# When eight blocks' queries are stored, read back and first used: an order of transfers, a table of twenty-four units, and the order of the features

## The chip, the core and the metric

The kernel runs on one core of a Trainium2 chip. The metric is the device time of one execution in microseconds (us). TensorE multiplies matrices, VectorE and ScalarE work element by element, GpSimd does the same more slowly, and SyncE only issues transfers. Each engine takes its instructions in order and meets the others through semaphores. A transfer issued by SyncE joins SyncE's own queue on the core's sixteen DMA engines.

## The reference

Four stages work on x of 4 x 1024 tokens with 256 features. Stages one and three are attention with 16 heads of 16 features over a context of 154 tokens; stage two is a mixture of 8 experts with the top 2 chosen; stage four is a feed-forward layer with quantised inputs and weights. Cut to what matters here:

```
def attention_0(query, key, value, mask, w_q, b_q, ...):      # stage one
    Q = (query @ w_q.T + b_q) -> heads                        # 4 x 16 x 1024 x 16
    K = (key @ w_k.T + b_k) -> heads;  V likewise             # 4 x 16 x 154 x 16
    scores = where(mask == 0, -1e30, Q K^T / sqrt(16))
    return softmax(scores) V -> features, @ w_o.T + b_o
def attention_1(q, k, v, mask, wo_w, wo_b):                   # stage three: no q, k, v weights
    return relu(softmax(q k^T + mask) v @ wo_w.T + wo_b)
x = x + attention_0(layernorm(x), ctx, ctx, mask0, ...)
x = x + experts(layernorm(x))
x = x + attention_1(layernorm(x), ctx, ctx, mask1, ...)
x = x + feed_forward(layernorm(x))
```

## The kernel before

**Blocks and passes.** The 4096 tokens are eight blocks of 512. Attention needs each row's maximum ahead of the exponential, so a block is gone through twice. The **first pass** multiplies queries with keys into PSUM (`pass1`, L825), and VectorE adds the mask and takes the maximum (`maxima`, L1118). It is cut into 24 units: units 0 to 19 hold three heads of a 128-token tile, units 20 to 23 the sixteenth head alone, so a block has 64 products and 64 maxima. Two PSUM banks take turns, so TensorE may be two units ahead of VectorE. The **second pass** computes the scores again, transposed, with the maxima as extra rows, and ScalarE takes the exponential.

**The prologue.** Before the main loop over blocks starts, each of the two attentions prepares the queries of all eight blocks. For block n: ScalarE normalises four tiles (`normalise`, L392); TensorE turns them (`turn`, L403); in the first attention ScalarE copies them out (`context`, L412) and TensorE multiplies with wq (`project`, L422); ScalarE rounds the product to bf16 (`first_part`, L436, or L439 in the second attention); VectorE takes the remainder (`remainder`, L447 or L451); ScalarE rounds that (`second_part`, L456); GpSimd takes what is left (`third_part`, L463). The three parts lie in a buffer of two slots, so `first_part(n)` waits until block n-2 has been stored. SyncE stores a block to `query_parts` in DRAM in six transfers of 128 KB (`store`, L371: three parts by two halves m of the features), and block 0 and block 1 are read back into `QS` in three transfers, 1.5 MB a block (`load_first_queries`, L595). Later blocks are read back in the main loop (`load_queries`, L601).

**Who stands behind whom.** The order of SyncE's transfers is written out by hand. A wait on SyncE holds back all transfers behind it, and `q_wait_stored(e, 0)` stands ahead of block 0's load. In each step n of the prologue ScalarE's order is: `context(n+1)`, `second_part(n-1)`, `normalise(n+2)`, `first_part(n)`. TensorE's is: `turn(n+1)`, units, `project(n,0)`, units, `project(n,1)`, units. VectorE's is: `remainder(n-1)`, the values, then the units' maxima of step n. Block 0's 24 units are spread over the steps by the table `AMONG`, two at each of the three places of a step; `project_values` takes places in steps 2 and 3 and shares the units' banks. GpSimd's is: `third_part(n)`, and in steps 0 and 4 of the first attention also the conversion of a block's first mask (`convert1`, L733), which waits for that mask's transfer. After step 7 come the last remainder, the negated maxima (`cut_max`), six units of block 1, and the main loop.

**The layout.** On chip the 128 features of a half stand with the head outside and the feature of the head inside (partition 16h + d). In DRAM the order is `(block, part, d, head, token)`, which the read back needs. Each partition row of a store is 1 KB.

## Time and profile before

| | us |
|---|---|
| median of three runs | 1445.88 |
| lowest and highest | 1440.35, 1447.37 |
| the profiled execution | 1441.78 |
| its span, which the trace covers | 1440.0 |
| first attention: prologue, main loop | 0 to about 108, to about 330 |
| experts | to about 821 |
| second attention: prologue, main loop | to about 923, to about 1183 |
| feed-forward | to 1440 |

The stages' limits are read from the profile's line of stages: the first exponential of each main loop starts at 108.26 and 923.71 us. Times in rows count from the start of the span. Busy times of different engines overlap and don't add up to the span. A timeline row gives the start, the length, engine, line, output and inputs, the count of instructions merged into it, and in brackets how long the engine had been idle and what ended that. PEclk is the granted TensorE clock, 1.00 for 2.4 GHz and 0.50 for 1.2 GHz.

### The profile page before, as it was taken

To read this page: it belongs to the slowest core of one execution; us is meant where nothing else is said; L and a number is where in the kernel's file an instruction comes from. 1 tells how busy PE (TensorE), PEld (TensorE's weight loads), DVE (VectorE), ACT (ScalarE), POOL (GpSimd) and SP (SyncE) were. 2 spreads that over 40 slices of the span, in tenths; PEclk is the share of its full clock that TensorE was granted. 3 is DMA by queue.
4 is the path that set the end of the run, shared out by engine and by line. 5 is a ranking of instruction groups with operands and counts; after the bars stand their busy time and mean duration, and the time that the engine had idled before them with its cause. 6 is when DMAs were issued, how large, how long until landed. Compare 5 with 4: busy or idle time off the path is not lost. (4 is left out here: it accounts for less than half of the span.)

```text
span 1440.0 us, 26150 instructions
## 1 busy us (share of the span) xinstructions
PE 1235.9 (86%) x7165; PEld 893.8 (62%) x7189; DVE 976.1 (68%) x3671; ACT 723.0 (50%) x1313; POOL 528.2 (37%) x546
## 2 busy tenths in 40 slices
PE   5759999998339999999999632699999959999998
PEld 3324555544338888888888421345555549999997
DVE  6468888825864555555555263788887279999995
ACT  4447887864702332333232252588888733434342
POOL 5345345320234455554444421314443313232322
PEclk9979999998779999999999755699999989999998
DMA  7754665108522333333233367434431000000000
GB/s 221 151 169 114 170 168 115 47 3 274 201 67 45 51 51 51 48 50 49 51 51 51 74 159 177 112 89 110 99 92 38 2 1 16 19 16 19 17 18 19
DMA packets 101579, 117.78 MB, mean 82 GB/s; under 512 B 23492, under 2 KB 85868, under 8 KB 101100
## 3 DMA queue, kind: packets, MB, share of 16 engines
q1 hardware_dynamic: 84480, 96.07, 24.7%
q0 software_dynamic: 13824, 18.88, 8.0%
q10 hardware_dynamic: 3180, 1.68, 0.6%
q8 instruction: 45, 0.74, 0.2%
q14 instruction: 50, 0.41, 0.1%
HBM read 78.42 MB, written 37.39 MB: 80 GB/s over the span
## 5 line engine op out<-in xcount | busy, mean ns | idle before, releaser
L1118 DVE CUSTOM_DVE_ANT_0 a_PS<-a_PS,a_raw 128x154 f32<-128x154 f32 x1024 | 292.0, 351 | 70.7 <-PE a_PS L825 69.0
L1085 ACT ACTIVATE a_E<-a_PS 128x512 f32<-128x512 f32 x320 | 188.8, 592 | 47.7 <-PE a_PS L860 23.3
L825 PEld LDWEIGHTS a_PS<-a_K,a_QS 96*128 96x128 bf16 x1024 | 83.9, 102 | 151.2 <-DVE a_rmax L1118 85.4
L1763 POOL DMA_INDIRECT acc_dram<-e_y,e_row_out x72 | 114.3, 1587 | 171.0 <-DVE e_y L1887 161.6
L825 PE MATMUL a_PS<-a_K,a_QS 96*128 96x154 bf16 x1024 | 141.0, 245 | 27.4 <-DVE a_rmax L1118 25.7
L1118 DVE DVE_READ_ACCUMULATOR2_ANT a_rmax<- 128x1 f32 x1024 | 145.2, 142 | 0.0
L1824 PE MATMUL e_yp<-m_W,e_hidT 128*128 x576 | 136.4, 380 | 0.8 <-ACT e_hidT L1859 0.8
L1824 PEld LDWEIGHTS e_yp<-m_W,e_hidT 128*128 128x128 f32 x576 | 104.0, 190 | 12.3 <-issue 1.2
L1805 PE MATMUL e_h<-m_W1high,e_xgT 128*128 x288 | 109.8, 422 | 1.0 <-DVE e_xgT L1873 1.0
L1859 ACT ACTIVATE e_hidT<-e_ht 128x512 f32<-128x512 f32 x72 | 43.1, 598 | 129.0 <-PE e_ht L1815 129.0
L1805 PE MATMUL e_h<-m_W2high,e_xgT 128*128 x288 | 102.7, 398 | 2.7 <-DVE m_W2low L1867 2.7
L1919 DVE TENSOR_TENSOR e_hid<-e_h,e_act 128x512 f32<-128x512 f32 x72 | 49.8, 692 | 76.2 <-PE e_h L1805 73.5
L864 PE MATMUL a_PS<-a_QS,a_K 99*128 99x512 bf16 x256 | 99.3, 388 | 2.1 <-issue 1.2
L770 POOL TENSOR_TENSOR a_o<-a_o,a_bo 128x256 f32<-128x256 f32 x56 | 40.7, 727 | 159.7 <-ACT a_o L1021 159.1
L2247 PE MATMUL f_yp<-wd,f_hqT 128*128 128x256 f32 (+1 forms) x576 | 86.2, 299 | 4.5 <-DVE f_hqT L2145 4.1
L2247 PEld LDWEIGHTS f_yp<-wd,f_hqT 128*128 128x128 f32 (+1 forms) x576 | 75.2, 195 | 18.2 <-DVE f_hqT L2145 13.7
L1754 POOL DMA_INDIRECT e_xg<-xn_dram,e_row_in x72 | 71.1, 988 | 39.2 <-DVE e_row_in L1880 13.7
L2185 POOL TENSOR_TENSOR f_xq<-f_v,f_scale 128x256 f32<-128x256 f32 x32 | 19.9, 621 | 167.8 <-issue 163.4
L1887 DVE TENSOR_SCALAR e_y<-e_yp,m_gate_of 128x256 f32<-128x256 f32 x72 | 34.8, 484 | 68.0 <-PE e_yp L1824 68.0
L1847 ACT ACTIVATE e_xgT<-e_xt 128x256 fp32r<-128x256 f32 x72 | 27.7, 385 | 105.5 <-PE e_xt L1792 105.5
L463 POOL TENSOR_TENSOR a_parts<-a_rest,a_parts 128x1024 bf16<-128x1024 f32 x16 | 34.0, 2123 | 118.1 <-ACT a_parts L456 118.1
L2213 PE MATMUL f_gate<-wgu,f_xqT 128*128 128x352 f32 x384 | 74.2, 343 | 1.4 <-DVE f_xqT L2140 1.4
(282 smaller groups left out, 2873.9 us busy)
## 6 DMA issues: line engine op xcount, KB each, us to landing
query_parts<-a_parts SPq DMA_DIRECT2D x96, 128.0 KB
a_QS<-query_parts SPq DMA_DIRECT2D x48, 192.0 KB, 3.0
a_QS<-query_parts SPq DMA_DIRECT2D x48, 128.0 KB, 3.1
a_raw<-in_mask SPq DMA_DIRECT2D x14, 308.0 KB, 4.1
X<-in_x SPq DMA_DIRECT2D x4, 1024.0 KB, 11.3
W<-in_w1T SPq DMA_DIRECT2D x8, 512.0 KB, 5.7
acc_dram<-X SPq DMA_DIRECT2D x1, 4096.0 KB, 14.6
m_W<-in_w2T SPq DMA_DIRECT2D x8, 512.0 KB, 10.5
```

The costliest lines, as they stand in the source:

```text
L825: mm = e.matmul(S1[:, v % 2, i * SK:(i + 1) * SK], QS[0:ROWS, k, h, t * P:(t + 1) * P], K[0:ROWS, b % 2, h, :], start=(i == 0), stop=True, ...
L864: mm = e.matmul(bank, K[0:ROWS + 3, n // 2 % 2, 4 * g + j, 0:KM], QS[0:ROWS + 3, k, 4 * g + j, :], start=False, stop=True, skip_group_chec ...
L1085: e.activation(E[:, g % 2, j + 1, :], S2[:, G % 3, :], ACT.Exp).then_inc(exp_done, 1)
L1118: mx = e.tensor_tensor_reduce(s, s, M1[:, k, t, :], 1.0, -3e38, ALU.add, ALU.max, rmax[:, k, t, h:h + 1])
L1754: e.indirect_dma_start(out=xg[:, k, :], out_offset=None, in_=xn_dram, in_offset=bass.IndirectOffsetOnAxis(ap=row_in[:, k, :], axis=0)).the ...
L1763: e.indirect_dma_start(out=acc_dram, out_offset=bass.IndirectOffsetOnAxis(ap=row_out[:, k, :], axis=0), in_=y[:, k, :], in_offset=None, co ...
L1805: mm = e.matmul(h[:, k, :], xgT[:, k, xi, c, :], W[wi][:, bass.ds(x, 1), c, :].rearrange("p e f -> p (e f)"), start=(c == 0 and i == 0), s ...
L1824: mm = e.matmul(yp[:, 0:D], hidT[:, k, c, :], W3[:, bass.ds(x, 1), c, :].rearrange("p e f -> p (e f)"), start=(c == 0), stop=(c == FC - 1))
L1859: e.activation(hidT[:, k].rearrange("p c t -> p (c t)"), ht[:], ACT.Copy).then_inc(hidT_ready, 1)
L1919: e.tensor_tensor(hid[:, k, :], h2[:, k, :], act[:, k, :], ALU.mult).then_inc(hid_ready, 1)
L2213: mm = e.matmul(ps[:, a, 0:HALF], xqT[:, t % 2, xi, c, :], wgu[:, wi, c, first + a * HALF:first + (a + 1) * HALF], start=(c == 0 and i == ...
L2247: e.matmul(yp[:, 0:D], hqT[0:n, t % 2, hi, c, :], wd[0:n, wi, c, :], start=(c == 0 and i == 0), stop=False)
```

## The change

It has four parts.

1. **SyncE's order.** Block 0 is read back after block 1's store in place of before it, and block 1 after the stores of blocks 2 and 3 in place of after that of block 1. The output weights go from behind block 2's store to behind block 7's. Block 1's first mask goes behind block 4's store, and block 5's store comes ahead of the second mask.
2. **`AMONG`.** Block 0's 24 units stand in steps 5, 6 and 7 (9, 9 and 6, three at a place) in place of steps 4 to 7 (6 each).
3. **The order of the features.** On chip they now stand with the feature of the head outside (partition 8d + h of a half), as in DRAM. In the first attention VectorE reorders wq once (`order_weights`), and the bias is read in that order. In the second attention `normalise` writes its 256 columns in the new order, one element in eight (32 bytes apart) after the other.
4. **The stores** therefore take a partition's rows in memory's order: 16 x 8 x 512 where it was 8 x 16 x 512. Six transfers of 128 KB a block remain.

```diff
@@ make_queries
-        xnT, wq = put("xnT", [P, 2, KC, BLK]), sb("wq", [P, KC, D])
+        xnT, wq, wq_in = put("xnT", [P, 2, KC, BLK]), sb("wq", [P, KC, D]), put("wq_in", [P, KC, D])
         bqs = sb("bq", [P, KC])
+        free[0] -= KC * D * 4
...
-        e.dma_start(bqs[:], bq).then_inc(w_loaded, 16)
+        e.dma_start(bqs[:], bq.rearrange("(h d) m -> d h m", d=DK)).then_inc(w_loaded, 16)
+
+    def order_weights(e):
+        e.wait_ge(w_loaded, 32)
+        for m in range(KC):
+            e.tensor_copy(wq[:, :, m * P:(m + 1) * P].rearrange("p c (d h) -> p c d h", d=DK),
+                          wq_in[:, :, m * P:(m + 1) * P].rearrange("p c (h d) -> p c d h", d=DK)).then_inc(w_ordered, 1)
 
     def store(e, n):
         e.wait_ge(part2, n + 1)
         for m in range(KC):
             for c in range(3):
-                e.dma_start(query_parts[n, c, :, m * 8:(m + 1) * 8, :].rearrange("d h t -> h d t"),
-                            parts[:, n % 2, c, m, :]).then_inc(stored[n % 2], 16)
+                e.dma_start(query_parts[n, c, :, m * HM:(m + 1) * HM, :], parts[:, n % 2, c, m, :]
+                            ).then_inc(stored[n % 2], 16)
...
-            e.activation(xn[:, n % 2, t, :], X[:, T, :], ACT.Identity, bias=shift[:, T:T + 1],
+            normalised, x = xn[:, n % 2, t, :], X[:, T, :]
+            if not projected:
+                normalised = normalised.rearrange("p (c d h) -> p c h d", c=KC, d=DK)
+                x = x.rearrange("p (c h d) -> p c h d", c=KC, d=DK)
+            e.activation(normalised, x, ACT.Identity, bias=shift[:, T:T + 1],
                          scale=rstd[:, T:T + 1]).then_inc(xn_ready, 1)
@@ attention
-        AMONG = {4: FIRST_UNITS[0:6], 5: FIRST_UNITS[6:12], 6: FIRST_UNITS[12:18], 7: FIRST_UNITS[18:24]}
+        AMONG = {5: FIRST_UNITS[0:9], 6: FIRST_UNITS[9:18], 7: FIRST_UNITS[18:NU1]}
```

On SyncE, from block 0's store on in the first attention, stood (`query_parts<-a_parts` is a block's store, `a_QS<-query_parts` with 48, 32 and 16 rows a block's read back, `a_raw<-in_mask` block 1's first mask, `a_wo` and `a_bo` the output weights):

```order
L371 DMA query_parts<-a_parts 8x16x512 x6
L595 DMA a_QS<-query_parts 48x8192
L595 DMA a_QS<-query_parts 32x8192
L595 DMA a_QS<-query_parts 16x8192
L371 DMA query_parts<-a_parts 8x16x512 x6
L595 DMA a_QS<-query_parts 48x8192
L595 DMA a_QS<-query_parts 32x8192
L595 DMA a_QS<-query_parts 16x8192
L371 DMA query_parts<-a_parts 8x16x512 x6
L612 DMA a_raw<-in_mask 128x4x154
...
L637 DMA a_wo<-in_woT 128x2x256
L638 DMA a_bo<-in_bo 128x256
L371 DMA query_parts<-a_parts 8x16x512 x6
```

and at the same place stands now:

```order
L381 DMA query_parts<-a_parts 16x8x512 x12
L609 DMA a_QS<-query_parts 48x8192
L609 DMA a_QS<-query_parts 32x8192
L609 DMA a_QS<-query_parts 16x8192
L381 DMA query_parts<-a_parts 16x8x512 x12
L609 DMA a_QS<-query_parts 48x8192
L609 DMA a_QS<-query_parts 32x8192
L609 DMA a_QS<-query_parts 16x8192
L381 DMA query_parts<-a_parts 16x8x512 x6
L626 DMA a_raw<-in_mask 128x4x154
```

Block 1's store went ahead of block 0's read back, two stores stand between the two read backs, and the outer count of a store went from 8 to 16.

On TensorE, from `turn(5)` on (L403, now L417; `a_PS<-a_K,a_QS` are the first pass' products, three to a unit, `a_PS<-a_xnT,a_wq` one half of a projection), stood:

```order
L403 MATMUL a_PS<-ident,a_xn 128x128 x8
L825 MATMUL a_PS<-a_K,a_QS 128x154 x6
L422 MATMUL a_PS<-a_xnT,a_wq 128x512 x2
L825 MATMUL a_PS<-a_K,a_QS 128x154 x6
L422 MATMUL a_PS<-a_xnT,a_wq 128x512 x2
L825 MATMUL a_PS<-a_K,a_QS 128x154 x6
L403 MATMUL a_PS<-ident,a_xn 128x128 x8
L825 MATMUL a_PS<-a_K,a_QS 128x154 x6
L422 MATMUL a_PS<-a_xnT,a_wq 128x512 x2
L825 MATMUL a_PS<-a_K,a_QS 128x154 x6
L422 MATMUL a_PS<-a_xnT,a_wq 128x512 x2
```

and at the same place stands now:

```order
L417 MATMUL a_PS<-ident,a_xn 128x128 x8
L436 MATMUL a_PS<-a_xnT,a_wq 128x512 x4
L417 MATMUL a_PS<-ident,a_xn 128x128 x8
L840 MATMUL a_PS<-a_K,a_QS 128x154 x9
L436 MATMUL a_PS<-a_xnT,a_wq 128x512 x2
L840 MATMUL a_PS<-a_K,a_QS 128x154 x9
L436 MATMUL a_PS<-a_xnT,a_wq 128x512 x2
L840 MATMUL a_PS<-a_K,a_QS 128x154 x9
L417 MATMUL a_PS<-ident,a_xn 128x128 x8
L840 MATMUL a_PS<-a_K,a_QS 128x154 x9
L436 MATMUL a_PS<-a_xnT,a_wq 128x512 x2
```

Step 4 has no units left, so its two projections stand together, and each place of steps 5 and 6 holds nine products where it held six.

## Rows read from the trace of the kernel before

**Rows 1.** Windows by stage: engine busy time, PEclk, share and GB/s of the DMA.

```profile
0.00:108.00 108.00, 68.36 (x269) 36.14 (x270) 63.02 (x265) 47.40 (x81) 47.24 (x41) 0.87 0.67 180
108.00:330.00 222.00, 209.81 (x1427) 116.14 (x1446) 167.53 (x999) 171.25 (x322) 87.95 (x93) 0.99 0.40 100
...
821.00:923.00 102.00, 40.86 (x193) 28.27 (x193) 56.12 (x261) 42.84 (x74) 30.02 (x28) 0.50 0.63 161
```

**Rows 2.** Who waited for whom, 18 to 110 us: us in total, times, longest.

```profile
POOL a_parts L463 <- ACT a_parts L456: 50.3, 8, 13.5
...
ACT a_parts L436 <- DMA query_parts<-a_parts: 23.2, 5, 10.4
...
DVE a_rest L447 <- ACT a_parts L436: 15.7, 4, 7.7
```

**Rows 3.** SyncE's issues, first prologue: start us, us, line, transfer, count.

```profile
35.92 3.84 SPq L371 DMA_DIRECT2D query_parts<-a_parts  x6
42.77 1.25 SPq L595 DMA_DIRECT2D a_QS<-query_parts  x3
44.07 3.93 SPq L371 DMA_DIRECT2D query_parts<-a_parts  x6
...
58.72 1.24 SPq L595 DMA_DIRECT2D a_QS<-query_parts  x3
```

**Rows 4.** ScalarE and GpSimd in the first prologue; brackets: idle before, releaser.

```profile
58.73 1.26 ACT L436 ACTIVATE a_parts<-a_PS,a_bq 128x512 bf16<-128x512 f32 x2 [8.97 <-DMA query_parts<-a_parts]
...
74.36 1.26 ACT L436 ACTIVATE a_parts<-a_PS,a_bq 128x512 bf16<-128x512 f32 x2 [10.37 <-DMA query_parts<-a_parts]
...
62.10 2.12 POOL L463 TENSOR_TENSOR a_parts<-a_rest,a_parts 128x1024 bf16<-128x1024 f32 x1 [8.09 <-ACT a_parts L456]
```

**Rows 5.** TensorE in the first prologue, same columns.

```profile
51.27 1.98 PE L422 MATMUL a_PS<-a_xnT,a_wq 128*128 128x512 f32 x4
...
55.19 0.57 PE L825 MATMUL a_PS<-a_K,a_QS 96*128 96x154 bf16 x6 [1.06 <-DMA a_QS<-query_parts]
```

**Rows 6.** Windows with load and store, store after load, and stores alone.

```profile
858.50:866.00 7.50, 1.94 (x8) 1.57 (x8) 0.70 (x2) 3.02 (x5) 3.94 (x3) 0.50 1.00 170
866.00:873.00 7.00, 0.00 (x0) 0.00 (x0) 0.00 (x0) 0.00 (x0) 0.00 (x0) 0.50 0.44 124
...
98.00:100.00 2.00, 0.10 (x2) 0.13 (x3) 1.62 (x7) 1.06 (x1) 0.15 (x1) 1.00 0.54 184
```

**Rows 7.** VectorE: first maximum and last remainder; mask conversion; the page's group.

```profile
76.47 0.32 DVE L1118 CUSTOM_DVE_ANT_0 a_PS<-a_PS,a_raw 128x154 f32<-128x154 f32 x1
...
97.28 1.41 DVE L447 SCALAR_TENSOR_TENSOR a_rest<-a_PS,a_bq,a_parts 128x512 f32<-128x512 f32 x2
...
79.93 2.27 POOL L733 TENSOR_SCALAR a_raw<-a_raw 128x616 f32<-128x616 int32 x1
...
L1118 DVE CUSTOM_DVE_ANT_0 a_PS<-a_PS,a_raw 128x154 f32<-128x154 f32 x1024 | 292.0, 351 | 70.7 <-PE a_PS L825 69.0
```

**Rows 8.** The second prologue: SyncE, ScalarE, GpSimd, VectorE.

```profile
857.15 1.25 SPq L595 DMA_DIRECT2D a_QS<-query_parts  x3
...
873.09 1.09 ACT L439 ACTIVATE a_parts<-a_PS 128x512 bf16<-128x512 f32 x2 [10.82 <-DMA query_parts<-a_parts]
...
889.24 1.09 ACT L439 ACTIVATE a_parts<-a_PS 128x512 bf16<-128x512 f32 x2 [11.10 <-DMA query_parts<-a_parts]
...
854.78 2.12 POOL L463 TENSOR_TENSOR a_parts<-a_rest,a_parts 128x1024 bf16<-128x1024 f32 x1 [4.76 <-ACT a_parts L456]
...
877.58 0.33 DVE L1118 CUSTOM_DVE_ANT_0 a_PS<-a_PS,a_raw 128x154 f32<-128x154 f32 x1 [2.51 <-PE a_PS L825]
...
911.77 1.28 DVE L451 TENSOR_TENSOR a_rest<-a_PS,a_parts 128x512 f32<-128x512 f32 x2
```

**Rows 9.** ScalarE's groups by shape: count, busy us, mean ns.

```profile
L1014 ACT ACTIVATE a_cnT<-a_PS 128x256 f32<-128x256 f32 x64 | 24.4, 382 | 26.6 <-PE a_PS L898 25.4
...
L439 ACT ACTIVATE a_parts<-a_PS 128x512 bf16<-128x512 f32 x16 | 8.6, 591 | 23.7 <-DMA query_parts<-a_parts 23.7
```

More of the change, by code:

```diff
@@ L332, in make_queries @@
 def make_queries(nc, tag, at, parts_from, room, sb, sem, PS, X, stats, ident, query_parts, projected):
+    HM = P // DK
+    assert HM * KC == H
     free = [at]
@@ L357, in make_queries @@
     (measured, w_loaded, xn_ready, tp_ready, xnT_ready, qp_ready, part0,
-     rest_ready, part1, part2) = (sem(n) for n in (
+     rest_ready, part1, part2, w_ordered) = (sem(n) for n in (
          "measured", "wq_loaded", "xn_ready", "tp_ready", "xnT_ready", "qp_ready", "part0", "rest_ready", "part1",
-         "part2"))
+         "part2", "wq_ordered"))
     stored = [sem(f"stored{k}") for k in range(2)]
     def load_weights(e, wqT, bq):
-        e.dma_start(wq[:], wqT.rearrange("(c p) t -> p c t", p=P)).then_inc(w_loaded, 16)
-        e.dma_start(bqs[:], bq).then_inc(w_loaded, 16)
+        e.dma_start(wq_in[:], wqT.rearrange("(c p) t -> p c t", p=P)).then_inc(w_loaded, 16)
+        e.dma_start(bqs[:], bq.rearrange("(h d) m -> d h m", d=DK)).then_inc(w_loaded, 16)
[4 more added lines that the diff above has]
+                          wq_in[:, :, m * P:(m + 1) * P].rearrange("p c (h d) -> p c d h", d=DK)).then_inc(w_ordered, 1)
     def store(e, n):
@@ L416, in project @@
             if n == 0:
-                e.wait_ge(w_loaded, 32)
+                e.wait_ge(w_ordered, KC)
             e.wait_ge(xnT_ready, KC * (n + 1))
@@ L464, in third_part @@
                         ALU.subtract).then_inc(part2, 1)
-    return load_weights, store, wait_stored, measure, norms, normalise, turn, context, project, first_part, remainder, second_part, \
+    return load_weights, order_weights, store, wait_stored, measure, norms, normalise, turn, context, project, first_part, remainder, second_part, \
         third_part, wait_parts, ln_scalar, x_loaded, xnT_ready, rest_ready
@@ L522, in attention @@
         projected, with_keys = projection is not None, key_inputs is not None
-        (q_weights, q_store, q_wait_stored, q_measure, q_norms, q_normalise, q_turn, q_context, q_project, q_first_part,
+        (q_weights, q_order_weights, q_store, q_wait_stored, q_measure, q_norms, q_normalise, q_turn, q_context, q_project, q_first_part,
          q_remainder, q_second_part, q_third_part, q_wait_parts, q_ln_scalar, x_loaded, q_turned, q_rest) = make_queries(
@@ L656, in _ @@
                 load_values(e, 0)
-            q_store(e, 0)
+            for n in range(2):
+                q_store(e, n)
             q_wait_stored(e, 0)
             load_first_queries(e, 0)
-            q_store(e, 1)
+            for n in range(2, 4):
+                q_store(e, n)
             q_wait_stored(e, 1)
             load_first_queries(e, 1)
-            q_store(e, 2)
+            q_store(e, 4)
             load_mask1(e, 1, 1)
-            load_output_weights()
-            q_store(e, 3)
-            load_mask2(e, 0, 1)
             if with_keys:
                 store_values(e)
-            q_store(e, 4)
+            q_store(e, 5)
+            load_mask2(e, 0, 1)
             if with_keys:
@@ L674, in _ @@
                 load_values(e, 0)
-            for n in range(5, NB):
+            for n in range(6, NB):
                 q_store(e, n)
+            load_output_weights()
             for n in (NB - 2, NB - 1):
@@ L909, in among @@
             def among(n, place):
-                for m, v in AMONG.get(n, [])[2 * place:2 * place + 2]:
+                for m, v in AMONG.get(n, [])[3 * place:3 * place + 3]:
                     pass1(m, v)
@@ L1171, in _ @@
             q_norms(e, 0)
+            if projected:
+                q_order_weights(e)
             if with_keys:
```

## The prediction

> **What bounds the kernel now.** The windows by stage come first. In the first attention's main loop TensorE is busy 209.8 of 222 us, but in the two prologues, 108 and 102 us long, it is busy 68.4 and 40.9 us, and no other engine fills them either [rows 1]. A prologue is bounded by a chain, and what it loses the whole kernel loses, since each main loop starts when its prologue's last block is ready.
>
> The waits name the chain: ScalarE's first part waited 23.2 us for the store of queries, VectorE's remainder 15.7 us for ScalarE and GpSimd's third part 50.3 us for ScalarE, the same wait handed on [rows 2]. SyncE's issues say why. Block 0's store was issued at 35.92, and its read back at 42.77, as soon as it had landed (3.0 us behind the last issue at 39.76). Block 1's store came after that, at 44.07, and ScalarE went on at 58.73 after 8.97 us of idle time [rows 3, 4]. So from the issue of the load to the landing of the store behind it 15.9 us passed. The same pair again: 58.72 to 74.36, 15.6 us [rows 3, 4]. In the second attention: 857.15 to 873.09 and 873.02 to 889.24, 15.9 and 16.2 us [rows 8]. In each prologue two such pairs stand in a row; that is where the idle time lies.
>
> The load itself is not that long: TensorE's first unit started when it had landed, at 55.19 [rows 5], 12.4 us after its issue. The rest is the store's. The windows show its form: while the load runs the DMA engines are busy 1.00 of the time at 170 GB/s, then for 7.0 us only 0.44 at 124 GB/s, and two microseconds with stores alone show 0.54 at 184 GB/s [rows 6]. I read that as stores on half the engines.
>
> **The change, part by part.** All times in the profiled execution's frame.
>
> *First prologue, order of transfers.* Block 1's store is ready to issue about 43.5 to 44 (it was issued right behind the load) and takes 3.9 us to issue; with the 3.0 us of block 0's it lands at about 50.7. Block 0's read back is then issued at 47.7, 4.9 later than before, and lands near 60. The first part of block 3 needs that store and block 3's projection, done at 53.25 [rows 5]; it ends about 54.1 in place of 59.99, and the third part ends at 58.5 in place of 64.2 [rows 4]. Block 2's store now takes the place behind the load: 47.7 + 15.9 = 63.6, where block 4's first part waits. On all engines its 0.87 MB (7.0 us at 124 GB/s) take half of 7.0 us: at most 3.5 us less, of which I take 2.5, since issue and the load's uneven end remain. So block 4's first part starts at 61.1 in place of 74.36. The worst is 63.6.
>
> *First prologue, the units.* None runs in step 4, so VectorE begins them after block 4's remainder. Before, the first maximum of step 5 began 2.1 us after such a first part (76.47 against 74.36) [rows 4, 7]: now at 63.2. From there all 24 units follow: 64 maxima of 0.285 (292.0 us over 1024) are 18.2 us [rows 7]; the remainders of blocks 5, 6 and 7 are 4 us (1.41 each, their ends overlapped). The rest are gaps in which TensorE projects between units. Before, the last 18 units (46 maxima, 13.1 us) and three remainders (4 us) took from 76.47 to 98.69, so 5.1 us were gaps [rows 7]; 24 units between five projections in place of six get 6. The last remainder ends at 91.4, where it ended at 98.69: 7.3 us.
>
> *The wait that comes in.* Block 1's first mask now stands behind block 1's read back and block 4's store: load issued at about 62.3 + 12.4 = 74.7, the store to 77.5, the mask's 0.31 MB at 170 to 184 GB/s 2 us more, 79.5. GpSimd's conversion (2.27, [rows 7]) stands ahead of its third part of block 5, which could start about 77; so that ends at 83.9, its store is issued to 87.6 and lands at 90.6. Block 7's first part waits for it and the last remainder ends near 93, not 91.4. I take 5.5 us of gain for the first prologue. Queued behind that GpSimd instruction are only the third parts; behind SyncE's wait for block 5's store are the second mask and the values, which GpSimd takes up after its last third part.
>
> *Second prologue.* There is no projection and no mask conversion on the way. GpSimd's third part of block 1 ends at 856.90 [rows 8]: its store issues from there to 860.7 and lands at 863.7, where ScalarE waited until 873.09. The read back is issued at 860.7; block 2's store lands 15.9 less 2.5 later, at 874.1, where ScalarE waited until 889.24 [rows 8]. The remainder of block 4 ends 2 us on; the units of steps 5 and 6 each wait 2.5 us for a turn and their first products, as before [rows 8]; with 18.2 us of maxima and three remainders of 1.28 that gives 903.1, and I add 0.5 for the single-head units. The last remainder ended at 913.05 [rows 8]: 9.4 us. Block 6's first part waits for block 4's store behind the second load (874 + 3 for block 3's store + 12.4 + 3 = 892); its remainder is only due at 899, so 7 us cover it.
>
> *Costed at nothing.* VectorE's two copies of 256 columns (about 0.4 us each, as other 128x256 work there) fall before the keys' products are all ready, and wq is first used some 7 us later. Without that cover they cost 0.8. The output weights are first needed in block 1 of the main loop; if they push the next keys and queries late, that is 2 us of transfer, 0.38 MB at 184 GB/s. Loads in the main loop keep shape and order.
>
> *The strided write.* No row shows one. Nearest are ScalarE's 128x256 at 382 ns and 128x512 at 591 [rows 9]: 256 more columns are 0.21 us. From below the write costs nothing (a gain is excluded: no fewer elements); twice the time per column is 0.21 an instruction, and sixteen of them (blocks 0 to 3) stand ahead of the third part of block 1: 3.4 us. I take nothing, the rows nearest being those that hold their rate for either source, and keep 3.4. The Trainium skill (Advanced Engine Details and Errata, section Memory Cachelines) states that accesses each falling on another 16-byte line of SBUF pay a penalty, without a size; 32 bytes apart they all do. That rule speaks against the change, and no run here shows it.
>
> **Sum.** 5.5 + 9.4 = 14.9 us. 1441.78 - 14.9 = 1426.9 for the execution profiled. That execution was 4.1 us under the median of three, so on the median's footing: 1431.0.
>
> The Trainium skill (DMA: Bandwidth & Descriptors, section Why a DMA increments its semaphore by 16 and not by 1) has a DMA use as many engines, up to 16, as divide the outermost counts of both sides. By that rule stores went from 8 engines to 16. The trace agrees for before, with 0.44 and 0.54.
>
> **Rivals.** *(A) The stores land no sooner*: the half share is the DRAM side's or the issue's own pace, not a number of engines. For it: six issues take 3.8 us anyway. Against: 7.0 us of tail. Then 2.5 us are lost twice: gain 9.9, 1436. *(B) The first prologue gives nothing*: mask, conversion, third part and store come some 5 us later than I have them, or nine units a step leave TensorE waiting at the low clock. Gain 9.4, 1436.5. *(C) The strided write doubles its columns*: 3.4 less, 1434.4. With A or B together, 1440. *(D) Slower*: the strided write is much dearer. Sixteen instructions on the path make it turn at 14.9 / 16 = 0.93 us more each, over four times their column time; at 1.5 us more, 24 us on the path, it takes 1431.0 + 24 = 1455. Against: ScalarE's groups by shape differ by columns alone. *(E) More*: the tails shrink by 3.5 each and the mask comes in time: 14.9 + 2 + 1.6, and 1.5 less gap: gain 20, 1426.
>
> **How the numbers follow.** Likeliest case 0.50, 1431; A 0.14; B 0.13; C 0.09; E 0.10; D 0.04. The range 1423 to 1440 takes in all but D and the doubled cases. 0.5%, about what a measurement of this kernel can tell from no change, is 7.2 us, or 1438.7. Faster by more: the likeliest, E, nearly all of A, B and C, 0.85; within: the rest of these, 0.11; slower: D, 0.04.
>
> **What would show it.** In the profile after: ScalarE's wait for the store in step 3 gone in the second prologue (863.7) and cut to under 3 us in the first; the wait of step 4 ending near 61 and 874 (63.6 and 876.6 under A); stores alone at a share above 0.54; ScalarE's normalising instructions as long in the second attention as in the first, or 0.2 us longer under C; the third part of block 5 behind the mask's conversion; the first exponentials near 102.8 (108.26 before) and 908.8 (923.71 before). The forecast is wrong if the main loops give it back, by TensorE waiting for queries or keys of block 2.

## The result, and the profile after

The changed kernel takes 1430.38 us (median of 5 runs, 1427.18 to 1433.9), where the kernel before takes 1445.88 in the same runs (median of 5, 1440.35 to 1447.37). The ratio is 0.9915, 95% interval 0.9895 to 0.9935, which is 12.3 us less (9.4 to 15.2); the two medians are 15.5 apart. The forecast was 14.9 less, 1431.0. The execution that was profiled took 1433.9 us, 3.5 above its median, while that of before lay 4.1 below its own. So the two traces differ by 7.9 us of span only (1440.0 and 1432.1). That is enough to see which stages moved, not to weigh the sum. In `kernel.py` of after, ScalarE's first part is L450 (was L436; in the second attention L453, was L439), the third part L477 (L463), a projection L436 (L422), a unit of the first pass L840 (L825), a maximum L1133 (L1118), the store L381 (L371), the read back L609 (L595).

First the windows by stage, in the columns of [rows 1] (window, its length, then busy us and count of TensorE's products, its weight loads, VectorE, ScalarE and GpSimd, the granted clock, the DMA share and GB/s); both prologues end at the first exponential here.

```profile
0.00:104.20 104.20, 67.97 (x271) 36.16 (x273) 63.65 (x267) 47.38 (x81) 46.32 (x40) 0.88 0.71 184
104.20:326.00 221.80, 212.13 (x1423) 117.05 (x1444) 165.93 (x998) 171.34 (x322) 88.91 (x94) 0.98 0.42 102
...
817.40:911.10 93.70, 41.85 (x195) 28.25 (x196) 56.04 (x261) 46.38 (x74) 30.04 (x28) 0.54 0.70 173
```

The prologues are the stages that became shorter: the first exponential of the first attention comes at 104.21 in place of 108.26, and that of the second 93.7 us after its start in place of 102.5 (923.71 - 821.17). The work in them is what it was, except that ScalarE is busy 46.4 us in the second one where it was 42.8; its strided writes are priced below.

SyncE's issues in the first prologue, to be held against [rows 3]: start, duration, line, transfer, count.

```profile
35.39 11.33 SPq L381 DMA_DIRECT2D query_parts<-a_parts  x12
46.76 1.52 SPq L609 DMA_DIRECT2D a_QS<-query_parts  x3
49.97 12.13 SPq L381 DMA_DIRECT2D query_parts<-a_parts  x12
62.14 1.53 SPq L609 DMA_DIRECT2D a_QS<-query_parts  x3
```

Two stores now go out ahead of each read back. ScalarE's and GpSimd's rows there, to be held against [rows 4]; brackets give the idle time before and what ended it.

```profile
53.21 0.69 ACT L450 ACTIVATE a_parts<-a_PS,a_bq 128x512 bf16<-128x512 f32 x1 [2.96 <-PE a_PS L436]
...
61.17 1.26 ACT L450 ACTIVATE a_parts<-a_PS,a_bq 128x512 bf16<-128x512 f32 x2 [3.11 <-DMA query_parts<-a_parts]
...
91.45 0.69 ACT L450 ACTIVATE a_parts<-a_PS,a_bq 128x512 bf16<-128x512 f32 x1 [3.87 <-PE a_PS L436]
94.39 0.69 ACT L450 ACTIVATE a_parts<-a_PS,a_bq 128x512 bf16<-128x512 f32 x1 [2.25 <-PE a_PS L436]
...
77.22 2.27 POOL L748 TENSOR_SCALAR a_raw<-a_raw 128x616 f32<-128x616 int32 x1 [10.55 <-DMA a_raw<-in_mask]
79.57 2.13 POOL L477 TENSOR_TENSOR a_parts<-a_rest,a_parts 128x1024 bf16<-128x1024 f32 x1
```

The wait for a store in step 3 (8.97 us before) is gone; that of step 4 ends at 61.17, where it ended at 74.36. From the load's issue to the landing of the store behind it 14.4 us pass, where 15.9 and 15.6 did. At the end of the prologue ScalarE no longer waits for a store but for projections. TensorE's rows say why.

```profile
64.27 0.57 PE L840 MATMUL a_PS<-a_K,a_QS 96*128 96x154 bf16 x3 [3.87 <-DVE a_rmax L1133]
64.63 3.71 PE L436 MATMUL a_PS<-a_xnT,a_wq 128*128 128x512 f32 x4
...
87.48 0.29 PE L840 MATMUL a_PS<-a_K,a_QS 96*128 96x154 bf16 x1 [1.82 <-DVE a_rmax L1133]
87.60 3.75 PE L436 MATMUL a_PS<-a_xnT,a_wq 128*128 128x512 f32 x4
...
92.07 2.28 PE L436 MATMUL a_PS<-a_xnT,a_wq 128*128 128x512 f32 x4
```

Two units are in flight at most, since there are two PSUM banks for them. The third unit at a place waits until VectorE has taken the maxima of the first (and VectorE takes them behind its remainder), and the projection is queued behind that unit. The hold is longest at block 5's first projection: the third unit ahead of it waits 3.87 us, for maxima that stand behind block 4's remainder, and the projection starts only at 64.63. In step 7 no transposition comes between, so block 7's first projection has six units in a row ahead of it. Block 7's two projections so start at 87.60 and 92.07, the first of them at the low clock, 3.75 us for what takes 1.92 at the high one. The last remainder ends at 95.86 (98.69 before), not at 93.

The second prologue: the waits by SyncE's issue and ScalarE, VectorE's remainder of block 4 and first maximum, the first exponential, and under them the windows that answer to [rows 6].

```profile
858.49 1.52 SPq L609 DMA_DIRECT2D a_QS<-query_parts  x3
...
860.31 1.08 ACT L453 ACTIVATE a_parts<-a_PS 128x512 bf16<-128x512 f32 x2
...
873.06 1.09 ACT L453 ACTIVATE a_parts<-a_PS 128x512 bf16<-128x512 f32 x2 [7.13 <-DMA query_parts<-a_parts]
...
873.76 1.29 DVE L465 TENSOR_TENSOR a_rest<-a_PS,a_parts 128x512 f32<-128x512 f32 x2 [11.46 <-ACT a_parts L453]
...
877.56 0.33 DVE L1133 CUSTOM_DVE_ANT_0 a_PS<-a_PS,a_raw 128x154 f32<-128x154 f32 x1 [2.51 <-PE a_PS L840]
...
911.11 0.60 ACT L1100 ACTIVATE a_E<-a_PS 128x512 f32<-128x512 f32 x1 [0.99 <-PE a_PS L875]
```
```profile
858.50:866.00 7.50, 2.35 (x10) 1.58 (x9) 1.29 (x2) 6.49 (x11) 5.56 (x4) 0.50 1.03 179
866.00:873.00 7.00, 0.00 (x0) 0.00 (x0) 0.00 (x0) 0.00 (x0) 0.00 (x0) 0.50 0.99 263
```

The second window is the clearest line of the trace: behind the load the DMA engines now move 263 GB/s at a share of 0.99, where it was 124 at 0.44. Part of that is the new order, by which a second store (block 3's, whose third part ends at 865.60) is already queued in this window; the experiments take the two apart. And VectorE sits idle for 11.46 us until block 4's first part comes, and takes its first maximum only at 877.56, since no unit stands in step 4 any more.

### The profile page after: what moved, and what is told of

It reads as the page before. It is cut to its first block and busy times, and to the rows that moved or that the text cites. A ratio compares the mean times of both kernels' runs of the same rounds, so it can differ in the third digit from the quotient of the medians.

```text
span 1432.1 us, 26152 instructions
## 1 busy us (share of the span) xinstructions
PE 1242.8 (87%) x7165; PEld 896.6 (63%) x7189; DVE 976.0 (68%) x3673; ACT 726.9 (51%) x1313; POOL 528.2 (37%) x546
## 5 line engine op out<-in xcount | busy, mean ns | idle before, releaser
L1133 DVE CUSTOM_DVE_ANT_0 a_PS<-a_PS,a_raw 128x154 f32<-128x154 f32 x1024 | 292.1, 351 | 71.5 <-PE a_PS L840 69.5
L840 PEld LDWEIGHTS a_PS<-a_K,a_QS 96*128 96x128 bf16 x1024 | 84.2, 103 | 148.5 <-DVE a_rmax L1133 86.5
L840 PE MATMUL a_PS<-a_K,a_QS 96*128 96x154 bf16 x1024 | 141.9, 246 | 24.2 <-DVE a_rmax L1133 23.1
L1133 DVE DVE_READ_ACCUMULATOR2_ANT a_rmax<- 128x1 f32 x1024 | 145.3, 142 | 0.0
L2202 POOL TENSOR_TENSOR f_xq<-f_v,f_scale 128x256 f32<-128x256 f32 x32 | 19.9, 621 | 167.9 <-issue 163.6
L1870 ACT ACTIVATE e_act<-e_h 128x512 f32<-128x512 f32 x72 | 43.1, 598 | 64.1 <-PE e_h L1822 64.1
## 6 DMA issues: line engine op xcount, KB each, us to landing
acc_dram<-X SPq DMA_DIRECT2D x1, 4096.0 KB, 14.6
```

The lines of the kernel that those rows point to most:

```text
L840: mm = e.matmul(S1[:, v % 2, i * SK:(i + 1) * SK], QS[0:ROWS, k, h, t * P:(t + 1) * P], K[0:ROWS, b % 2, h, :], start=(i == 0), stop=True, ...
L1133: mx = e.tensor_tensor_reduce(s, s, M1[:, k, t, :], 1.0, -3e38, ALU.add, ALU.max, rmax[:, k, t, h:h + 1])
L1870: e.activation(act[:, k, :], h1[:, k, :], ACT.Silu).then_inc(act_ready, 1)
```

## The experiments

All ratios are to the kernel before, run beside each group. "Last remainder" is where the last VectorE remainder of a prologue ends; in the second attention it is counted from that attention's first load, so that nothing earlier is mixed in. Before: 98.69, and 913.05 - 821.17 = 91.9; after: 95.86, and 901.86 - 817.43 = 84.4. These are single executions, and they scatter: block 0's first part starts at 28.9 to 30.5 us, and the same first prologue ends its last remainder at 95.9, 96.0 and 98.0 (the change and the two runs on the strided write), or at 93.8 and 95.1 (the fourth run and the one with filler). A difference of under 2 us in that column says nothing.

**The parts of the change, apart.** The first run has the kernel before with SyncE's new order alone:

```
-            q_store(e, 0)
+            for n in range(2):
+                q_store(e, n)
             q_wait_stored(e, 0)
             load_first_queries(e, 0)
-            q_store(e, 1)
+            for n in range(2, 4):
+                q_store(e, n)
...
+            load_output_weights()
```

> The kernel before with SyncE's new order alone (table and features as before). Theory 1, that the gain is the two pairs of load and store taken off the path of blocks 3 and 4: the waits of steps 3 go and those of step 4 end near 63.6 and 876.6 us; in step 4 the first pass waits for block 0's read back (landing near 60 and 873) and holds the projection behind it; gain over before 6 to 11 us. Rival, that order alone gives nothing because the units of step 4 wait for the later read back and hold the prologue: gain under 3 us. Stores alone keep a DMA share near 0.5.

The second has the features in memory's order alone (weights, biases, strided normalise and `query_parts[n, c, :, m * HM:(m + 1) * HM, :]`), with the order and the table of before.

> The kernel before with the features' order alone: stores 16 x 8 x 512, wq reordered, strided write in the second attention. If stores on twice the engines shorten only what lies behind a load, each of the four pairs (15.6 to 16.2 us from load's issue to store's landing) shortens by 2 to 3.5 us: the first prologue gains 4 to 6, the second 4 to 6 less about 2 for the strided write. In all 6 to 10 us faster than before. If the half share was not a number of engines, the pairs stay within 0.5 us and the kernel is 2 us slower.

The third is the change without the features, the fourth the change without its table:

```
-        AMONG = {5: FIRST_UNITS[0:9], 6: FIRST_UNITS[9:18], 7: FIRST_UNITS[18:NU1]}
+        AMONG = {4: FIRST_UNITS[0:6], 5: FIRST_UNITS[6:12], 6: FIRST_UNITS[12:18], 7: FIRST_UNITS[18:24]}
```

> The changed kernel with the features and stores as before: SyncE's order and the table of units. Theory: each step-4 wait ends 2 to 3 us later than in the changed kernel and the second prologue saves 2 us of strided writes; 2 to 5 us slower than the changed kernel, 8 to 12 faster than before. Rival, features don't matter: same as the changed kernel within 1 us.

> The changed kernel with the old table of units (6 each in steps 4 to 7, two at a place). Theory 1: in the changed kernel the third unit of a place puts the projection behind a maximum that VectorE only takes after the remainder; with two at a place it does not, and VectorE starts 2.5 us earlier. Then the last remainder of the first prologue comes near 91 us in place of 95.9 and that of the second near 900 in place of 902, and the kernel is 2 to 6 us faster than the changed one. Rival, that units in step 4 wait for block 0's read back (landing near 60) and hold back block 4's projection and its first part: the first prologue is 3 us longer than in the changed kernel, and the whole 1 to 3 us slower.

Measured:

| kernel | median us | ratio, 95% | last remainder, 1st | 2nd |
|---|---|---|---|---|
| order alone | 1432.47 | 0.9917 (0.9897 to 0.9936) | 95.5 | 81.5 |
| features alone | 1430.61 | 0.9907 (0.9887 to 0.9926) | 94.1 | 87.8 |
| order and table | 1437.5 | 0.9956 (0.9938 to 0.9974) | 98.3 | 85.0 |
| order and features | 1425.72 | 0.9878 (0.9857 to 0.9899) | 93.8 | 81.8 |
| all three (the change) | 1430.38 | 0.9915 (0.9895 to 0.9935) | 95.9 | 84.4 |

Each of order and features by itself gives as much as the whole change; together they give 17.6 us (0.0122 of 1443.18) and not the 12 + 13 that they give apart, for they shorten the same stall: in the second prologue the last remainder comes 10.4 us earlier by the order, 4.1 by the features, and 10.1 by both. The new table takes some 5 us of it back, with features (0.9878 to 0.9915) and without (0.9917 to 0.9956). Three of the four expectations missed. Order alone (12.0 us) and features alone (13.4) gave more than the 6 to 11 and 6 to 10 expected. Without the features the kernel is 5.9 us behind the change (2 to 5 expected) and 6.3 ahead of before (8 to 12 expected). With the old table it is 5.3 ahead of the change, as expected (2 to 6), though the first prologue's last remainder ended at 93.8 and not near 91.

What the features do to a transfer shows in the windows of the third run behind the same read back, where ScalarE waits 8.55 us:

```profile
861.40:869.00 7.60, 2.30 (x10) 1.57 (x8) 1.29 (x2) 5.11 (x10) 4.95 (x4) 0.50 1.01 212
869.00:876.00 7.00, 0.00 (x0) 0.00 (x0) 0.00 (x0) 0.32 (x1) 0.56 (x1) 0.50 0.58 141
```
```profile
877.87 1.08 ACT L439 ACTIVATE a_parts<-a_PS 128x512 bf16<-128x512 f32 x2 [8.55 <-DMA query_parts<-a_parts]
```

The read back was issued at 861.42: 16.45 us to the store's landing, against 14.57 in the change, and the second window has 141 GB/s at 0.58 in place of 263 at 0.99, with the same two stores queued. In the first prologue it is 16.59 (64.17 - 47.58) against 14.41. With features alone, and one store behind each load, the four pairs take 13.8, 14.2, 14.1 and 14.2 us where before had 16.0, 15.6, 15.9 and 16.2, and the window ahead of the store's landing (859 to 866) has 176 GB/s at 0.72 where before had 124 at 0.44. So at equal order the features are worth 1.4 to 2.2 us a pair, and the new order by itself makes a pair some 0.5 us longer.

In the fourth run the wait that the forecast had named appears, in its place. ScalarE and GpSimd there:

```profile
91.64 1.27 ACT L450 ACTIVATE a_parts<-a_PS,a_bq 128x512 bf16<-128x512 f32 x2 [6.46 <-DMA query_parts<-a_parts]
...
81.53 2.27 POOL L748 TENSOR_SCALAR a_raw<-a_raw 128x616 f32<-128x616 int32 x1 [8.39 <-DMA a_raw<-in_mask]
83.88 4.21 POOL L477 TENSOR_TENSOR a_parts<-a_rest,a_parts 128x1024 bf16<-128x1024 f32 x2
```

Block 5's third part stands behind the mask's conversion, both third parts then run at a stretch (x2), and block 7's first part waits 6.46 us for block 5's store. The first run has the same wait, 7.46 us.

**What the table costs, and where.** The changed kernel with the nine units of a step divided 2, 2 and 5:

```
-                for m, v in AMONG.get(n, [])[3 * place:3 * place + 3]:
+                for m, v in AMONG.get(n, [])[(0, 2, 4)[place]:(2, 4, 9)[place]]:
```

> The changed kernel with the same nine units per step, but divided 2, 2 and 5 among the three places of a step in place of 3, 3 and 3. Theory A (a third unit at a place waits for the maxima of the unit two before it, and the projection queued behind it on TensorE waits with it): with two units a place nothing holds the projections, the last remainder of the first prologue ends 2 to 3 us earlier than 95.9 (93 to 94) and that of the second, where there are no projections but a transpose, about 1 us earlier: 1427, ratio 0.989. Theory B (nine units in three steps are simply denser for VectorE, and remainders queue behind maxima): the five units behind the second projection put the next step's remainder off instead: 1430 to 1432, ratio 0.9915 or above.

Measured: 1427.74, ratio 0.9881 (0.9851 to 0.9910). TensorE at block 7's projections, and ScalarE:

```profile
83.41 0.57 PE L840 MATMUL a_PS<-a_K,a_QS 96*128 96x154 bf16 x3 [0.39 <-DVE a_rmax L1133]
83.77 3.13 PE L436 MATMUL a_PS<-a_xnT,a_wq 128*128 128x512 f32 x4
86.73 0.30 PE L840 MATMUL a_PS<-a_K,a_QS 96*128 96x154 bf16 x2
86.87 1.92 PE L436 MATMUL a_PS<-a_xnT,a_wq 128*128 128x512 f32 x4
```
```profile
87.51 0.69 ACT L450 ACTIVATE a_parts<-a_PS,a_bq 128x512 bf16<-128x512 f32 x1 [1.81 <-DMA query_parts<-a_parts]
88.83 0.69 ACT L450 ACTIVATE a_parts<-a_PS,a_bq 128x512 bf16<-128x512 f32 x1 [0.63 <-PE a_PS L436]
```

The second projection starts at 86.87 where it started at 92.07, and the last remainder ends at 90.8, 5.0 us earlier (2 to 3 were expected of theory A). Most of that is won at one place: block 5's first projection starts at 60.04 in place of 64.63, since no third unit stands ahead of it, and the projections behind it keep 3.5 to 5.2 us of lead. Block 7's first projection has seven units in a row ahead of it here, and the last of them waits only 0.39 us. With it the wait that the forecast named becomes visible: 1.81 us for block 5's store at 87.51. In the second attention the last remainder stays, where 1 us less was expected: 84.6 us from the start against 84.4. That attention has no projections to hold up, so the run tells the two costs of the table apart. In the first prologue it is the third unit ahead of a projection. In the second it is the nine units a step with step 4 empty, whatever their division. With the table of before VectorE's first maximum in that attention, here of the fourth run, stands ahead of block 4's remainder:

```profile
868.41 0.33 DVE L1133 CUSTOM_DVE_ANT_0 a_PS<-a_PS,a_raw 128x154 f32<-128x154 f32 x1 [8.93 <-PE a_PS L840]
```

That is 53.7 us after the stage's start (814.70), as soon as block 0's queries have landed, where the change has 60.1 (877.56 - 817.43); the last remainder comes 2.7 us earlier (81.8 against 84.4). Most of the rest of the 6.4 us is lost to the units that now stand ahead of block 4's remainder (873.35, 3.85 us behind the first part at 869.50; 0.7 us in the change).

**The wait for the mask, taken away.** The fourth run's kernel, with block 1's first mask issued ahead of block 4's store:

```
+            load_mask1(e, 1, 1)
             q_store(e, 4)
-            load_mask1(e, 1, 1)
```

> The order and the features of the change with the table of before (the fourth run), and one further edit: block 1's first mask is issued ahead of the store of block 4 in place of behind it. In the fourth run the store of block 5 was issued only at 86.0 us, behind a mask conversion of GpSimd that waited for the mask and began at 81.5, and ScalarE waited 6.5 us for it in step 7 (first part of block 7 at 91.64). Theory (this in-order wait is the one that the forecast named, and it shows as soon as the products don't hide it): the third part of block 5 starts at about 79.5, store 5 is issued at 82, block 7's first part starts 3 to 4 us earlier, the last remainder ends at 89 in place of 92.4, and the time is 2 to 3 us under that run's 1425.7: 1423, ratio 0.986. Rival: the projections of TensorE, at the low clock, hold step 7 anyway, as they do in the changed kernel: last remainder 91.5 or later, 1425, ratio 0.9875.

Measured: 1422.33, ratio 0.9852 (0.9828 to 0.9875). The texts of the last group call this kernel that of the seventh run; it is this one. It ran again there, beside two others:

> The kernel of the seventh run once more, unchanged, to stand beside the two others of this group on the same chip: 1422.3 and 0.985, with the first maxima of the main loops at 99.5 and 905.6 us.

Measured: 1422.78, ratio 0.9868 (0.9843 to 0.9893), first exponentials at 98.75 and 904.21. GpSimd and ScalarE in the first of the two:

```profile
75.78 2.27 POOL L748 TENSOR_SCALAR a_raw<-a_raw 128x616 f32<-128x616 int32 x1 [1.42 <-DMA a_raw<-in_mask]
79.36 2.12 POOL L477 TENSOR_TENSOR a_parts<-a_rest,a_parts 128x1024 bf16<-128x1024 f32 x1 [1.30 <-ACT a_parts L470]
```
```profile
88.75 1.26 ACT L450 ACTIVATE a_parts<-a_PS,a_bq 128x512 bf16<-128x512 f32 x2 [2.34 <-DMA query_parts<-a_parts]
```

The conversion is over before the third part is due (GpSimd now waits for ScalarE ahead of it), the wait of step 7 falls from 6.46 to 2.34 us, and the last remainder ends at 91.1 in place of 93.8, 2.8 us of the 3.4 that the theory had (its 92.4 for the fourth run is where that remainder begins). The ratios of the two runs, 0.9852 and 0.9868, stand against the fourth run's 0.9878: 1.4 to 3.8 us less, which the intervals alone do not settle. Against the changed kernel's 0.9915 both are clear: this version beats both kernels.

**Block 4's units behind its projections.** The same kernel, with the six units of step 4 all at the third place:

```
-                for m, v in AMONG.get(n, [])[2 * place:2 * place + 2]:
+                for m, v in AMONG.get(n, [])[0 if n == 4 else 2 * place:6 * (place == 2) if n == 4 else 2 * place + 2]:
```

> The kernel of the seventh run (order, features, table of before, block 1's first mask early: 1422.3) with one edit: block 4's six units stand behind its second projection, in place of two ahead of the first, two between the projections and two behind. There block 4's first part waited 6.8 us for a projection of TensorE, which was queued behind units that waited for block 0's load (first part at 64.83, remainder at 69.66). Theory: first part of block 4 at 61 to 62, its remainder at about 67, everything behind it 2 to 2.5 us earlier, last remainder of the first prologue at 88.5 in place of 91.1; the second attention has no projection to hold and stays as it is: 1420, ratio 0.9835. Rival: the stores of blocks 4 and 5 and VectorE's maxima set the pace there anyway, and the last remainder stays within 1 us of 91: 1422, ratio 0.985.

Measured: 1422.5, ratio 0.9851 (0.9828 to 0.9875). The place behaves as expected: block 4's first part at 62.66 waits 3.49 us for the store where it waited 6.7 for a projection, and its remainder is at 66.52 in place of 68.97 in the run beside it, although this execution had started 1.6 us later (block 0's first part at 30.54 against 28.98). The last remainder ends at 89.0 against 90.4. The end of the run shows none of that: 1422.5 against 1422.8, which is the time of the rival and not the 1420 of the theory.

**The strided write.** Two runs. In one the normalise of the second attention reads with the stride and writes in order:

```
-                normalised = normalised.rearrange("p (c d h) -> p c h d", c=KC, d=DK)
-                x = x.rearrange("p (c h d) -> p c h d", c=KC, d=DK)
+                normalised = normalised.rearrange("p (c d h) -> p c d h", c=KC, d=DK)
+                x = x.rearrange("p (c h d) -> p c d h", c=KC, d=DK)
```

> The changed kernel, with one edit in the second attention's normalise (16 instructions of ScalarE): the output is written in order and the input is read with the stride instead of the other way round. The features then end up in another order than the output needs, so the values are not the reference's; sizes and traffic are the same. If the writes at a stride of 32 bytes are what costs 2.64 us per four instructions (2.06 before), they go back to 2.06 us and the time falls by at most the 2.3 us of all sixteen, more likely by under 1.5 since only the first four lie ahead of the rest: 1429 to 1430.4, ratio to the kernel before 0.990 to 0.9915. Rival: reads at that stride cost as much as writes: 2.6 us per four and 1430.4, no difference.

That text is wrong on two points. Only the order in which one instruction walks through its elements is exchanged, each lands where it did, and the kernel computes the same. And the read's stride is not the write's: in the input the feature of the head stands inside, so the instruction steps over 16 fp32 elements, 64 bytes, where the write stepped over 8, 32 bytes. In the other run there is no stride at all:

> The changed kernel with the second attention's normalise writing in order, as before the change, and nothing put in its place: that attention then works on features in the wrong order, so its values are not the reference's, with the same sizes, stores and loads. It prices the strided write alone. The 16 instructions take 2.06 us per four in place of 2.64. If the strided write costs what it takes where nothing hides it, the gain is at most 2.3 us (1428, ratio 0.990); if only the first eight or twelve lie on the path, 1.1 to 1.7 us. Rival: it is hidden: 1430.4 and 0.9915, within 0.5 us.

Measured: 1433.04, ratio 0.9923 (0.9901 to 0.9945), and 1430.81, ratio 0.9905 (0.9880 to 0.9930). Four instructions in the change, with the read strided, and without a stride, one line of each trace:

```profile
845.49 2.64 ACT L406 ACTIVATE a_xn<-X,a_ln_shift,a_ln_rstd 128x256 f32<-128x256 f32 x4
```
```profile
847.48 2.94 ACT L406 ACTIVATE a_xn<-X,a_ln_shift,a_ln_rstd 128x256 f32<-128x256 f32 x4
```
```profile
847.37 2.06 ACT L403 ACTIVATE a_xn<-X,a_ln_shift,a_ln_rstd 128x256 f32<-128x256 f32 x4
```

A write at 32 bytes' stride costs 0.145 us more an instruction, a read at 64 bytes' 0.22; no run has both at one stride. In the path the write is 1.1 us: the second attention's first read back is issued 41.06 us after the stage's start in the change and 39.93 without the stride (860.39 - 820.46), and the first exponential comes 93.7 and 92.6 us after it. With the read strided the load is issued at 42.34. The whole kernel's time does not tell the two apart.

**The clock at the main loop's start.** The fourth run's kernel, in the second attention with one more product behind each unit of blocks 5 to 7 and six ahead of the transposition of the maxima, into a PSUM bank that nothing reads:

```
+                    if not with_keys and n >= 5:
+                        keep_warm(1)      # matmul(Y1, K[0:ROWS, 0, 0, 0:KM], QS[0:ROWS, 0, 0, :])
...
+            if not with_keys:
+                keep_warm(6)
```

> The order and the features of the change with the table of before (the fourth run: 1425.7, first exponential of the second attention's main loop at 905.7, its second block's maxima stored at 927.4), and in the second attention only one extra matrix product of 96x512 bf16 into an unused PSUM bank behind each unit of blocks 5 to 7, and six ahead of the transposition of the first maxima: work that nothing reads. Theory (the main loop's start runs at 1.2 GHz for some 10 us after the first exponential because TensorE was half idle before, and so part of what the prologue gains is given back): the granted clock reaches 1.00 before or within 5 us of the first exponential, at most 2 us of it are lost to the added products, and the time falls by 1 to 4 us: 1422 to 1425. Rival: the added products do not bring the clock up and only stand in the way: first exponential 1 to 4 us later, 1427 to 1429, ratio 0.989.

Measured: 1429.76, ratio 0.9899 (0.9877 to 0.9921), with the first exponential 94.1 us after the stage's start in place of 91.0. Three windows of this run, the last one around the first exponential (910.14), and under them the fourth run's that answers to the second:

```profile
880.00:885.00 5.00, 2.94 (x17) 1.33 (x16) 5.00 (x33) 1.14 (x3) 0.00 (x0) 0.84 0.53 126
...
895.00:900.00 5.00, 3.75 (x11) 1.21 (x12) 4.22 (x21) 2.16 (x4) 2.21 (x2) 0.50 0.33 95
...
910.00:915.00 5.00, 4.78 (x25) 3.04 (x22) 3.60 (x25) 3.88 (x7) 0.00 (x0) 0.50 1.07 178
```
```profile
895.00:900.00 5.00, 2.32 (x12) 1.34 (x13) 2.40 (x9) 1.35 (x2) 2.74 (x3) 0.50 0.50 136
```

TensorE was busier than without the filler. The granted clock rose once, in the window from 880, and was back at 1.2 GHz from 885 on and at the main loop's start. The theory falls in this form: the filler did not bring the clock up, and the prologue is 3.1 us longer, as the rival had it. The ratios, 0.9899 against the fourth run's 0.9878, overlap in their intervals.

## Why the prediction was right, and where its steps were not

*The order of transfers, both prologues: right.* The wait of step 3 is gone in both; that of step 4 ended at 61.17 (61.1 forecast), and the first maximum of step 5 came at 63.29 (63.2). That these agree to 0.1 us is partly luck: the read back was issued 0.9 us earlier than forecast (46.76 against 47.7), half of it because this execution started 0.5 us earlier, and the store landed 1.0 us later behind it (14.4 us against 13.4). In the second prologue it ended at 873.06 in a run whose stage began 3.74 us earlier (817.43 against 821.17). In the frame of before that is 876.8 where I had 874.1, 2.7 us late. Two terms make it up. The read back was issued at 862.2 in that frame, 1.5 late, of which 1.1 is the strided write that I had at nothing. And from its issue to the store's landing 14.6 us passed where I had 13.4.

*The stores on all engines: right in kind, somewhat too large.* Share 0.99 and 263 GB/s is what the rival A denied, and the third run, without the features, has 0.58 and 141 in their place. The rule of the Trainium skill that I had weighed (DMA: Bandwidth & Descriptors, section Why a DMA increments its semaphore by 16 and not by 1) agrees with this: the outermost count went from 8 to 16. The store's rows also lie one behind another in DRAM now, in runs of 8 KB, where the store stepped 16 KB from row to row, and no run tells the two apart. Against 15.9 the change takes 1.3 to 1.5 us off a pair (14.4 and 14.6), not 2.5. But 15.9 belongs to the old order: at the new one the pair takes 16.6 and 16.5 without the features, so they take off 2.2 and 1.9, and the other 0.6 us comes in with the new order, which I had at nothing; single executions scatter by as much (the fourth run, with order and features, has 13.8). The load does not explain it: it takes 13.1 us to TensorE's first unit in the change (59.83 - 46.76) and as much without the features (60.64 - 47.58), and 12.3 in the fourth run.

*The wait that comes in: there, but not what decides.* The mask landed at 77.2 (79.5 forecast) and the third part of block 5 ended at 81.7 (83.9). Nothing waited for it, since ScalarE was then waiting for a projection. **This is the step that failed:** "The rest are gaps in which TensorE projects between units", 6 us of them. From the first maximum at 63.29 to the last remainder's end at 95.86 it is 32.6 us; less 18.2 of maxima and 4 of remainders, the gaps were 10.4. Three units ahead of a projection hold it back, and the low clock doubles it: the last remainder ended at 95.9, not at 93. The mechanism stood among the rivals ("nine units a step leave TensorE waiting at the low clock"), as one that would take the whole gain of 5.5; it took 2.7 (98.69 - 95.86 = 2.8 were left). The run with 2, 2 and 5 units takes that cause away and gets 5.0 us, and shows my wait with 1.8 us; the fourth run, with six units a step, shows it with 6.5 us; and with the mask early 2.3 us of it are left. So the two terms erred in opposite directions: the gaps were too small by 4.4 us, and the 1.6 us that I had added for the mask cost nothing.

*The second prologue: 7.5 us at the last remainder in place of 9.4* (91.9 to 84.4), by the 2.7 us above less 0.7 us that I had too much behind them. To the first exponential it is 8.9 (102.5 to 93.7), for the tail between the two took 9.3 us in place of 10.7. In the first prologue that tail shrank too, from 9.57 to 8.35, which lifts the 2.83 us to 4.05; I had no such term.

*Costed at nothing.* VectorE's two copies take 0.68 us together, and VectorE is through the keys' products at 17.5 us where it was 18.1, so they cost nothing, as forecast. The strided write cost 1.1 us in the path, a third of rival C's 3.4: the trace has 0.145 us an instruction where C had 0.21, and not all sixteen are on the path. The Trainium skill (Advanced Engine Details and Errata, section Memory Cachelines) names a penalty for such accesses without a size; these rows agree that there is one, for writes at 32 bytes' stride and for reads at 64.

*The main loops: not forecast.* They give part of it back, and not by queries or keys that come late, as I had it for the case that I am wrong. Windows around the start of the first main loop, of before and then of after, tell by what: the clock column (third from the right).

```profile
108.00:111.00 3.00, 2.78 (x17) 1.72 (x15) 1.87 (x12) 2.01 (x4) 2.92 (x2) 0.52 0.26 65
111.00:114.00 3.00, 2.19 (x21) 0.96 (x20) 2.89 (x21) 2.42 (x5) 2.84 (x3) 1.00 0.98 153
```
```profile
108.00:111.00 3.00, 2.90 (x16) 1.54 (x17) 2.64 (x20) 1.61 (x3) 2.84 (x3) 0.50 1.26 138
111.00:114.00 3.00, 3.00 (x10) 1.30 (x9) 1.23 (x9) 1.30 (x3) 1.41 (x1) 0.62 0.87 213
114.00:117.00 3.00, 2.78 (x27) 1.15 (x26) 2.81 (x23) 2.68 (x5) 2.76 (x3) 1.00 0.17 37
```

The main loop starts 4.05 us earlier after the change, but the clock goes up at about 113 in place of 111, so it runs some 9 us at 1.2 GHz in place of 3, and the store of block 1's maxima comes only 2.06 us earlier (125.00 against 127.06). In the second attention the same: the high clock comes some 11 us behind the first exponential, where it came 3, and 3.1 of the 8.9 us are lost by 934.10 (943.57 before). Of the profiled executions' 7.9 us the account is 4.05 - 2.0 in the first attention's start, 1.7 between there and the second attention, 8.9 - 3.1 in that one, and -1.6 behind it. The DMA engines are busier there too (share 1.26 from 108 to 111, 0.26 before), but no engine that the chain needs waits for a transfer between the first exponential and that store. What grew is TensorE's own time: in that stretch it is busy 19.9 us of 20.8 where it was 17.4 of 18.9, and in the second attention, with 118 products in both traces, 22.4 of 23.0 where it was 18.9 of 19.9, at a granted clock of 0.78 and 0.76 in place of 0.93. So the low clock accounts for the loss in these two stretches. What decides when it rises is left open; the one run that tried to raise it did not manage to, and the 1.6 us at the end have no cause here.

So the sum came out right (12.3 us, 9.4 to 15.2, against 14.9) with its two terms too large: the prologues gave 4.05 + 8.9 = 12.9 us in the profiled executions, and the main loops then took some 5 us back that the forecast did not have. The medians do not show that loss at that size. That the median came within 1 us of 1431.0 is therefore luck in part.

## What to carry to other kernels

When a chain of transfers is shortened, look at what was laid out to hide it: a table of work that fitted the old stall (here, which products stand between which projections) can cost more than it brings once the stall is gone, and of three edits made together one cost 5 of the other two's 17.6 us. In an in-order queue count how many steps of a two-bank pipeline are placed ahead of the one that others wait for: here, with two units ahead of block 5's first projection it went through, and with a third it waited 3.9 us for the other engine. Change the parts one at a time, since either of two parts that shorten one stall alone gave 12 to 13 of the 17.6 us that both gave together.

## What the runs showed of the hardware that was not expected

- With the outermost count of the stores at 16 in place of 8 (and their rows one behind another in DRAM), two queued stores moved 263 GB/s at a DMA share of 0.99 where they had moved 141 at 0.58, and one store 176 at 0.72 where it had moved 124 at 0.44; behind a load in the same queue this is worth 1.4 to 2.2 us of 16 from the load's issue to the store's landing.
- ScalarE on 128x256 fp32: 0.52 us an instruction in order (2.06 for four), 0.66 with the write at 32 bytes' stride (2.64), 0.74 with the read at 64 bytes' (2.94).
- Extra matrix products in TensorE's waits (busy 3.75 us of 5 in place of 2.32) raised the granted clock for one window of 5 us only, left it at 0.50 at the main loop's start, and cost the prologue 3.1 us.
